# Attention turns of four steps: the third step's weighted sums as halves over four column tiles

**Profiler page.** The page is one execution under the profiler, slowest core; times in us unless marked ns, Lnnn a source line. Parts: engine busy times, 40 slices in busy tenths (PEclk is TensorE's granted clock), DMA queues, the critical chain, the costliest instruction groups (busy, mean ns, idle before and its releaser), DMA issues.

```text
span 2864.1 us, 60666 instructions
## 1 busy us (share of the span) xinstructions
PE 2715.3 (95%) x25297; PEld 1265.9 (44%) x25297; DVE 2279.2 (80%) x2943; ACT 2075.1 (72%) x3927; POOL 621.5 (22%) x506
## 2 busy tenths in 40 slices
PE   4899999999689999999999999999999999999987
PEld 3455555555333434434344343443444434444337
DVE  4899999999388788787887877878788787887844
ACT  4688889888547777777777777777777777777762
POOL 0566666666001010110100101101011010110100
PEclk6899999999879999999999999999999999999997
DMA  3000000000480101011010110101101001010003
GB/s 99 7 24 19 25 19 24 19 24 24 174 251 1 24 1 24 1 24 24 1 24 2 22 24 1 24 9 16 24 1 24 15 10 24 1 24 1 1 1 92
DMA packets 92580, 82.21 MB, mean 29 GB/s; under 512 B 61108, under 2 KB 82197, under 8 KB 91285
## 3 DMA queue, kind: packets, MB, share of 16 engines
q1 hardware_dynamic: 92085, 78.29, 10.4%
q10 hardware_dynamic: 224, 0.07, 0.0%
HBM read 39.60 MB, written 32.11 MB: 25 GB/s over the span
## 4 chain that ended last, share of the span: by engine, by line
PE 84%; ACT 7%; DVE 5%; issue 2%; DMA 1%; SPq 1%; POOL 0%; POOLq 0%; ACTq 0%; DVEq 0%
PE ps L1685 21%; PE ps L1658 19%; PE ps L1708 19%; PE ps L1718 3%; PE ps L1487 3%; DVE arena L1150 3%; PE ps L1506 2%; PE ps L1670 2%; PE ps L1479 2%; PE ps L1497 2%; PE ps L1518 2%; ACT arena L882 1%; PE ps L1763 1%; ACT arena L734 1%; PE ps L1534 1%
## 5 line engine op out<-in xcount | busy, mean ns | idle before, releaser
L1261 DVE TENSOR_REDUCE arena<-ps 128x2 f32<-128x896 f32 (+1 forms) x1408 | 1454.7, 1078 | 354.1 <-PE ps L1658 354.0
L902 ACT ACTIVATE arena<-ps 128x512 f32<-128x512 f32 (+1 forms) x2464 | 1268.9, 602 | 347.2 <-PE ps L1685 333.8
L1685 PE MATMUL ps<-arena 97*128 97x512 f16 x2800 | 818.5, 356 | 10.8 <-ACT arena L902 1.2
L1658 PE MATMUL ps<-arena 96*128 96x448 f16 x2800 | 771.6, 357 | 11.1 <-DVE arena L1251 8.6
L1708 PE MATMUL ps<-arena 128*32 128x512 f32 (+2 forms) x7328 | 666.6, 456 | 0.7 <-DVE arena L1283 0.7
L1685 PEld LDWEIGHTS ps<-arena 97*128 97x128 f16 x2800 | 251.1, 99 | 441.1 <-ACT arena L902 183.6
L1708 PEld LDWEIGHTS ps<-arena 128*32 128x32 f32 x7328 | 238.0, 109 | 406.7 <-ACT arena L902 200.7
L631 POOL TENSOR_TENSOR tok<-arena,tok 128x128 f32<-128x128 f32 (+1 forms) x112 | 47.6, 425 | 1540.1 <-DVE arena L1283 1540.1
L1658 PEld LDWEIGHTS ps<-arena 96*128 96x128 f16 x2800 | 226.7, 99 | 286.3 <-DVE arena L1261 101.5
L576 POOL TENSOR_TENSOR arena<-arena 113x784 f32<-113x784 f32 x128 | 192.6, 1505 | 156.5 <-DVE arena L1126 156.5
L571 POOL TENSOR_TENSOR arena<-arena 113x784 f32<-113x784 f32 x128 | 192.6, 1505 | 86.0 <-DVE arena L1115 85.9
(11 more groups left out here) (184 smaller groups left out, 2520.7 us busy)
## 6 DMA issues: line engine op xcount, KB each, us to landing
arena<-qk_scratch SPq DMA_DIRECT2D x96, 196.0 KB, 4.0
qk_scratch<-arena SPq DMA_DIRECT2D x16, 448.0 KB, 5.2
arena<-ximg SPq DMA_DIRECT2D x16, 400.0 KB, 7.0
arena<-in_x SPq DMA_DIRECT2D x4, 1568.0 KB, 10.8
xa_scratch<-arena SPq DMA_DIRECT2D x32, 196.0 KB, 1.9
res_scratch<-arena SPq DMA_DIRECT2D x32, 196.0 KB, 2.0
arena<-xa_scratch SPq DMA_DIRECT2D x4, 1568.0 KB, 8.3
arena<-res_scratch SPq DMA_DIRECT2D x4, 1568.0 KB, 12.0
```

The costliest lines, as they stand in the source:

```text
L902: act.activation(pk[0:rows, x % DEPTH, QC * m:QC * m + n], ps[0:rows, w % SB, 0:n], ACT.Exp, scale=float(C) ** -0.5).then_inc(att["exp"], 1)
L1261: dve.tensor_reduce(mxp[0:rows, p, 2 * u:2 * u + k], ps[0:rows, at_:at_ + k, 0:KN], AX_X, ALU.max)\
L1658: last = pe.matmul(ps[:, MB + 2 * (j % 2) + n % 2, 0:KN], q2[p][0:96, T * t:T * t + T], k2[p][0:96, KN * m:KN * m + KN], start=True, stop= ...
L1685: last = pe.matmul(ps[:, bank, at_ % QC:at_ % QC + chunk_cols(c)], k2[p][0:97, T * t:T * t + T], q2[p][0:97, QC * c:QC * c + chunk_cols(c) ...
```

**Timings so far.**

| what | value |
| --- | --- |
| median of three runs | 2875.22 us (2869.75 to 2876.68) |
| span of the profiled execution | 2864.1 us |
| PE busy | 2715.3 us (95%) x25297 |
| DVE busy | 2279.2 us (80%) x2943 |
| ACT busy | 2075.1 us (72%) x3927 |
| share of L1708 in the chain that ended last | 19% (L1685 21%, L1658 19%) |
| L1708 PE matmuls | x7328, 666.6 us busy, mean 456 ns |
| granted clock from 900 to 2700 us | 1.00 |

**Task.**

```python
q = jnp.einsum('bsd,de->bse', x, Wq) + bq
k = jnp.einsum('bsd,de->bse', x, Wk) + bk
v = jnp.einsum('bsd,de->bse', x, Wv) + bv
scores = jnp.einsum('bqd,bkd->bqk', q, k) / jnp.sqrt(jnp.asarray(d, x.dtype))
attn = jax.nn.softmax(scores, axis=-1)
out = jnp.einsum('bqk,bkd->bqd', attn, v)
return out + x
```

**Patch.** In a turn of three steps the third step's two key tiles already take each half of its 512 queries to a column tile of its own (tile 2i + h for key tile i and half h). The change does the same in turns of four steps. There the third step used 512 columns on column tiles 0 and 1. The fourth step has the short key tile alone and goes as before, as quarters of 128 columns over the four column tiles.

```diff
                 full = c < NQ - 1
                 turn_of = [k for k in turns if x in k][0]
-                alone = full and (len(turn_of) == 3 and x == turn_of[2])
+                alone = full and turn_of.index(x) == 2
                 for i, (t, at_) in enumerate(tiles):
 
                     parts = 4 if t == NT - 1 and full else 2 if alone else 1
                     w = n // parts
                     for h in range(parts):
                         g = h if parts == 4 else 2 * i + h if parts == 2 else (2 * (turn_of.index(x) % 2) + i if full else t % 4)
                         last = pe.matmul(ps[C * g:C * (g + 1), AVB, w * h:w * h + w], vf[p][:, t, :],
                                          pk[:, x % DEPTH, at_ + w * h:at_ + w * h + w],
                                          start=(t < 4), stop=(t >= NT - 4), skip_group_check=True)
```

**Predicted.** TensorE was taken to set the pace where the change acts: 96 blocks x 0.43 us = 41 us off 2875.2 us gives 2834; with a little taken off the gain (39 us), predicted 2836 us, range 2829 to 2847 us.

**Effect.** Change in run time: -1.2%.

The changed kernel takes 2838.04 us in the median (2837.46 to 2841.66, four runs), against 2874.06 us before (2869.75 to 2876.68, four runs). The ratio is 0.9879, with a 95% interval of 0.9865 to 0.9893, so the gain is 31 to 39 us by the interval and 36.0 us by the medians. The profiled execution took 2838.35 us, with a span of 2836.6 us. The two profiled spans differ by 27.5 us only, because the part ahead of the weighted sums happened to take longer in the second: the first L1708 starts at 869.7 us against 863.9 us before. From there to the end of the last sums it took 33.3 us less. TensorE's granted clock is 1.00 (its higher level, 2.4 GHz) in every stretch of 200 us from 900 to 2100 us, as before.

A forecast was written before the change was run, and what follows sets the result against it.

The forecast's parts named there:

- A block costs its columns on the busiest tile: Four-step block of sums: 1152 columns become 896, 256 fewer at 1.67 ns each, 0.43 us less, leaving 1.64 us.
- The added passes and weight loads hide: Four-step block: four added passes and weight loads cost no time, since eight loads fit in 0.16 us.
- The strongest way to the other side: Four-step block paced by passes, about 0.1 us each: four more cost 0.4 us in 96 blocks, 2914 us; slower, chance 0.02.
- All of it is on the path: End of four-step block: whole 0.43 us counts; ScalarE's wait per copy shrinks from 1.12 to about 0.7 us.
- 96 blocks, all alike, at 0.43 us: All four-step blocks of sums: 96 x 0.43 = 41 us saved, 2875.2 to 2834 us.
- the allowance: Turns where TensorE then waits for VectorE or ScalarE: a little taken off the 41 us, leaving a 39 us gain.

**Why the prediction was right.**

The main cause of the gain, 36.0 us (2874.06 to 2838.04), is that the third step of 96 blocks of weighted sums now streams 256 columns on each of four column tiles, in place of 512 on each of two. A block is the sums of one turn, read from their first matmul to the next matmul of another line; a pass is one of the two records of a float32 product. TensorE is the engine that the others wait for there. In four of the six full query chunks of an image the block went from 2.062 to 1.648 us. With the same halves and the same number of passes, but both halves on one column tile, the kernel took 2873.67 us, against 2871.56 us for the kernel before in that comparison: the column tiles are the cause, not the smaller products.

Point by point:

- *A block costs its columns on the busiest tile: 1.67 ns each, 0.43 us for the 256 taken away.* Right. The runs show 0.413 us (1.61 ns a column), also where the halves were taken out of three-step blocks (1.43 to 1.84 us).
- *The added passes and weight loads hide.* Right. Four more passes at unchanged columns cost 0.028 us a block, and eight more, from quarters in place of halves over the four tiles, cost 0.005 us.
- *The strongest way to the other side: about 0.1 us a pass, 2914 us.* These two runs rule it out. The 2.13 us for twenty passes and 1.50 us for sixteen were columns, not passes: 32 passes with 896 columns took 1.65 us. The Trainium skill (TensorE: Matmul & The Clock Gate, section "Part 3: Packing small matmuls — row/col tiling") says that small products on different tiles of the array run concurrently, at some 4 ns of issue for each tile; the trace agrees in kind, at 7 ns a pass (0.028 us for four). The same section lists that weight loads overlap running matmuls only where the row group differs, though it also lets a load into the background weight buffer go ahead. All products here use all rows and differ in the column tile alone, and eight of their loads took 0.16 us together beside running matmuls. So the measurement decides against the narrow rule for column tiles; which of the two ways it went isn't shown.
- *All of it is on the path, since ScalarE's wait for the end of the sums shrinks and doesn't vanish.* Right. That wait shrank from 107.9 to 72.4 us, and no gap between the blocks grew by more than 0.003 us.
- *96 blocks, all alike, at 0.43 us; about 2 us off for turns in which TensorE then waits for VectorE or ScalarE.* Wrong in part. The blocks aren't alike: one in six saved only 0.097 us and one only 0.335 us, which is 16 x (0.316 + 0.078) = 6 us of loss. Of that, 16 x (0.128 + 0.075) = 3 us is a wait for ScalarE, so the allowance was right in kind; but the wait was there before the change, hidden by the slack of two column tiles. The other 3 us is a row of small products on column tile 3, which the sum left out. With a gain of 0.413 us and not 0.43 that makes 33 us by the blocks, where 39 us were forecast. That the forecast of 2836 us came within 2 us of the median is in part luck: by the blocks alone the time would be 2841 us, and the runs (a gain of 31 to 39 us) don't tell the two apart.

The cause of those two smaller gains was in the trace of before, in the code between the first and the second step: up to four small products (L1670), which write a row at partition 96 and so belong to column tile 3. Before, the third step left column tiles 2 and 3 free, and all that the row cost was hidden there: the block took 2.06 us with or without it. Now that all four tiles are full, two things count.

The first is the row's own time on tile 3. A three-step block with four row products, in which nothing waits, takes 1.620 us in place of 1.430 us, 0.190 us more. The second is a wait. In the blocks of chunks 4 and 5 the row has to wait until ScalarE's exponentials free its PSUM bank, and starts 0.145 us after one of them ends; that is 0.075 and 0.128 us later behind the block's start than in other blocks, and the sums issued behind the row are late by it on column tile 2 too. In chunk 5 both together are 0.318 us, where 0.317 us are missing. In chunk 4 the row is a single product of 64 queries, and the wait is nearly the whole 0.079 us.

The runs bear that out. With the change in the two last chunks alone, their blocks had the same 1.73 and 1.96 us. With the last key tile kept off column tile 3 in chunk 5, the block fell from 1.965 to 1.850 us; 1.853 us is what column tile 2 needs with the wait and its 40 added columns. With the row issued ahead of the first step, the blocks of chunks 4 and 5 fell to 1.648 and 1.812 us, and the gaps ahead of them grew by about as much, 0.093 and 0.154 us: the wait had only moved. And without halves in three-step turns, a row in such a block cost nothing (1.843 us with and without). A run without the wait was not made.

**What to carry to other kernels.**

Where small products share TensorE by column tiles, add up the columns of each tile, everything that writes to its 32 partitions included, and level the sums. A transfer of work to an idle tile pays only as far as that tile has room, and small helpers with an output at a fixed partition are easily overlooked. A helper that has to wait for another engine also holds up what is issued behind it, on other tiles too. Issue a small product whose result another engine waits for ahead of the long ones, and take its time out of the share of its own tile: both together took a further 24.6 us off the changed kernel (2838.04 to 2813.45 us), two thirds as much as the change itself.

**What the runs showed of the hardware that I had not expected.**

A small product's result is seen late when a long one was issued ahead of it, even on other column tiles. The row's copy started 1.16 us behind the start of its block wherever the row stood behind the first step: at 1520.90 for a block from 1519.74, at 1561.70 for one from 1560.54. In the second of these the row itself had started 0.13 us later than in the first, and its copy came no later: what set the copy's start was the first step, not the row. With the row ahead of the first step the copy of a full row started 0.52 to 0.72 us behind the row's start, without idle time on ScalarE before it. The likely reading is that matmuls end in the order of their issue, so that the row was held by the two passes of 0.43 us each of the first step. The Trainium skill (TensorE: Matmul & The Clock Gate, section "Part 3: Packing small matmuls — row/col tiling") states that matmuls on tiles start and end in strict program order. For the ends the runs agree with it, as far as the copy's start tells: the profile's modelled end of the row, 1520.14 us, lies 0.76 us ahead of the copy that waited for it. A row's end was not measured directly. For the starts the trace says otherwise: in the block from 1560.54 us a sum on column tile 2 starts at 1560.70 us, ahead of the row's last three products at 1560.74 us and after, which stand before it in the program.

The second: 256 columns more or less were worth 0.413 us in each block without a row, in turns of four steps (2.062 to 1.648 us) and of three (1.430 to 1.843 us where the halves were taken out).
